# Running a dense head in 256-row pieces between the slots of a cross layer

**Trace summary.** One profiled execution on the slowest core, in us unless ns is written; L12 is line 12 of the kernel. 1 busy time (PEld: TensorE's weight loads), 2 busy tenths in 40 slices (PEclk: granted clock), 3 DMA queues, 4 the chain that ended last, 5 costly groups with the idle time before them and its releaser, 6 DMA issues.

```text
span 1262.3 us, 14286 instructions
## 1 busy us (share of the span) xinstructions
PE 1145.2 (91%) x5056; PEld 367.9 (29%) x5056; DVE 1111.7 (88%) x521; ACT 843.7 (67%) x894; POOL 917.1 (73%) x582
## 2 busy tenths in 40 slices
PE   0496989999999999999999999999999999999898
PEld 0321222322222232323322232323332232223243
DVE  0394979999899999999999999999999999999800
ACT  0475748686677677686767676777877676766342
POOL 7786788788888878887888878887888785444200
PEclk9997999999999999999999999999999999999999
DMA  2434364452537464553635473645535363633100
GB/s 50 135 120 140 132 190 155 146 183 79 152 140 203 146 189 157 146 197 99 183 105 177 140 205 141 193 156 145 198 109 170 106 180 135 205 136 109 41 6 1
DMA packets 88497, 176.68 MB, mean 140 GB/s; under 512 B 20741, under 2 KB 67589, under 8 KB 72281
## 3 DMA queue, kind: packets, MB, share of 16 engines
q1 hardware_dynamic: 72040, 171.53, 40.2%
q0 software_dynamic: 16384, 4.23, 4.2%
HBM read 156.28 MB, written 19.41 MB: 139 GB/s over the span
## 4 chain that ended last, share of the span: by engine, by line
DVE 34%; issue 15%; DMA 13%; PE 7%; ACT 3%; SPq 1%; DVEq 0%; ACTq 0%
DVE slot L446 30%; DMA rep_b<-rows_dram 13%; PE acc L522 3%; DVE z L456 2%; PE s_ps L613 1%; DVE z L463 1%; ACT s_sb L686 1%; ACT x_sb L674 1%; SPq L240 1%; PE x_ps L613 1%; PE tr L613 1%; SPq L262 1%; PE tr L603 0%; PE tr L605 0%; PE x_ps L605 0%
## 5 line engine op out<-in xcount | busy, mean ns | idle before, releaser
L522 PE MATMUL acc<-slot,w_sb 128*64 128x512 f32 x3840 | 873.1, 600 | 42.7 <-DVE slot L446 42.5
L382 POOL DMA_INDIRECT emb<-in_tbl,ids_sb x512 | 484.5, 946 | 152.8 <-issue 147.0
L522 PEld LDWEIGHTS acc<-slot,w_sb 128*64 128x64 f32 x3840 | 261.6, 137 | 643.0 <-issue 428.8
L403 POOL TENSOR_TENSOR pool_prod<-s_sb,rep_b 128x4096 f32<-128x4096 f32 x32 | 286.9, 8966 | 100.0 <-PE acc L522 79.1
L446 DVE TENSOR_TENSOR slot<-x_ps,rep_a 128x2048 f32<-128x2048 f32 x128 | 286.6, 2279 | 8.6 <-ACT x_ps L695 8.5
L446 DVE TENSOR_TENSOR slot<-x_ps,rep_b 128x2048 f32<-128x2048 f32 x128 | 286.4, 2277 | 0.0
L686 ACT ACTIVATE s_sb<-x_sb 32x1024 f32<-32x1024 f32 x256 | 270.1, 1055 | 5.0 <-ACT x_sb L674 0.8
L446 DVE TENSOR_TENSOR slot<-s_ps,rep_a 128x2048 f32<-128x2048 f32 x98 | 220.5, 2277 | 5.3 <-ACT squares L659 4.9
L522 PE MATMUL acc<-pool_prod,w_sb 128*64 128x512 f32 x768 | 176.3, 594 | 2.3 <-POOL pool_prod L403 2.3
L674 ACT ACTIVATE x_sb<-acc 64x512 f32<-64x512 f32 x256 | 151.2, 591 | 34.4 <-PE acc L522 31.5
L446 DVE TENSOR_TENSOR slot<-tr,rep_a 128x2048 f32<-128x2048 f32 x62 | 138.8, 2278 | 30.0 <-ACT tr L647 22.1
(11 more groups left out here) (61 smaller groups left out, 259.2 us busy)
## 6 DMA issues: line engine op xcount, KB each, us to landing
rep_b<-rows_dram SPq DMA_DIRECT2D x64, 1024.0 KB, 6.7
rep_a<-rows_dram SPq DMA_DIRECT2D x62, 1024.0 KB, 8.3
rows_dram<-x0t SPq DMA_DIRECT2D x128, 128.0 KB, 2.4
partner<-rows_dram SPq DMA_DIRECT2D x480, 32.0 KB
emb<-in_tbl,ids_sb POOLq DMA_INDIRECT x512
w_sb<-in_W SPq DMA_DIRECT2D x2, 512.0 KB
rows_dram<-x0t SPq DMA_DIRECT2D x32, 32.0 KB, 1.9
z_dram<-z SPq DMA_DIRECT2D x16, 64.0 KB
```

What stands on the lines that cost most here:

```text
L382: nc.gpsimd.indirect_dma_start(emb[i % 2][:, m, :], None, tables[m][:, :], bass.IndirectOffsetOnAxis(ap=ids_sb[:, i % IDS, m:m + 1], axis= ...
L403: nc.gpsimd.tensor_tensor(pool_prod[layer][:, :, :, :], s_sb[layer][:, :, :].unsqueeze(2).broadcast_to([P, 2, n, CH]), rep_tiles(s, t, n), ...
L522: last = nc.tensor.matmul(bank[H * c:H * c + H, :], weight, moving[:, c, :], start=start, stop=stop)
```

**Timings so far.**

| what | before |
|---|---|
| median of three launches | 1264.49 us |
| profiled launch, its time | 1264.11 us |
| profiled launch, its span | 1262.3 us |
| VectorE busy | 1111.7 us (88%) |
| TensorE busy, as modelled | 1145.2 us (91%) |
| ScalarE busy | 843.7 us (67%) |
| GpSimd busy | 917.1 us (73%) |
| VectorE, one slot product | 2279 ns (line 446, x_ps by rep_a) |
| ScalarE, one hidden tile of 128 by 512 (line 793) | 687 ns |
| mean granted TensorE clock | 0.99 |
| bytes moved by DMA | 176.68 MB |

**Computes.**

```python
e = stack([tbl_m[ids[:, m]] for m in range(32)], axis=1)      # (2048, 32, 16)
xk, outs = e, []
for W in (W0, W1, W2):                                        # (32, 32 or 64, 64)
    xk = relu(einsum('bmd,bhd,mhk->bkd', e, xk, W))           # (2048, 64, 16)
    outs.append(sum(xk, axis=2))                              # (2048, 64)
h = concatenate(outs + [dense_ctx], axis=1)                   # (2048, 208)
h = maximum(h @ W_top1 + b_top1, 0)                           # (2048, 512)
h = maximum(h @ W_top2 + b_top2, 0)                           # (2048, 256)
y = h @ W_top3                                                # (2048, 1)
```

**Patch.** The dense layers run in eight pieces of 256 batch columns. Of the first seven, the first hidden layer runs in steps 5, 9, ..., 29 and the second in steps 7, 11, ..., 31; each is cut in two halves that TensorE takes ahead of slots 1 and 3 of layer 2, with the third dense layer of the piece before put ahead of the second hidden layer's first half. All of them use the `tr` bank, which ScalarE empties at the end of the step. VectorE writes the sums of layers 0 and 1 straight into the operand `z_sub`; those of layer 2 are copied there by ScalarE. The eighth piece runs after the last step. The first and second weights share one buffer and are loaded anew for each piece. In the last step of layer 2, ScalarE keeps the step before's output (`keep_relu2`) after showing x and no longer ahead of it.

```diff
+NC = 2 * P
+SUBS = B // NC
+MLP1 = {4 * n + 5: n for n in range(SUBS - 1)}
+MLP2 = {4 * n + 7: n for n in range(SUBS - 1)}
...
+            def load_first_weights(n):
+
+                if n > 0:
+                    sp.wait_ge(mlp_full, second_units(n - 1))
+                sp.dma_start(z_sub[H:H + D, 1, :], dense_t[:, bass.ts(n, NC)]).then_inc(dense_in, 16)
+                sp.dma_start(wt1[0], w_top1[0:2 * H, :]).then_inc(wt1_in, 16)
+                sp.dma_start(wt1[1][0:H + D, :], w_top1[2 * H:, :]).then_inc(wt1_in, 16)
...
-                nc.vector.tensor_reduce(z01[:, :], relu01[:, :, :], AX.X, ALU.add).then_inc(z01_summed, 1)
+                nc.vector.tensor_reduce(z_sub[:, 0, bass.ts(i % 2, P)], relu01[:, :, :], AX.X, ALU.add).then_inc(z01_summed, 1)
...
+            def first_hidden(n, c):
...
+                for half in range(2):
+                    of = P * (2 * c + half)
+                    bank = tr[:, c, bass.ts(half, NC)]
+                    nc.tensor.matmul(bank, wt1[0][:, of:of + P], z_sub[:, 0, :], start=True, stop=False)
+                    nc.tensor.matmul(bank, wt1[1][0:H + D, of:of + P], z_sub[0:H + D, 1, :], start=False, stop=True)\
+                        .then_inc(mlp_full, 1)
+
+            def second_hidden(n, c):
...
+                for q in range(F1 // P):
+                    last = nc.tensor.matmul(tr[:, c, 0:NC], of[:, q, P * c:P * (c + 1)], h1[:, q, :],
+                                            start=(q == 0), stop=(q == F1 // P - 1))
+                last.then_inc(mlp_full, 1)
+
+            def to_y(n):
+
+                pe.wait_ge(mlp_out, second_units(n))
+                for q in range(F2 // P):
+                    last = nc.tensor.matmul(tr[0:1, 1, NC:2 * NC], wt3[:, q:q + 1], h2[:, q, :],
+                                            start=(q == 0), stop=(q == F2 // P - 1))
+                last.then_inc(mlp_full, 1)
...
+                    if layer == 2 and k in (1, 3):
+                        if after - 1 in MLP1:
+                            pe.wait_ge(slot_full, slots_end(0, min(after, STEPS - 1)))
+                            first_hidden(MLP1[after - 1], k // 2)
+                        elif after - 1 in MLP2:
+                            pe.wait_ge(slot_full, slots_end(0, min(after, STEPS - 1)))
+                            if k == 1 and MLP2[after - 1] > 0:
+                                to_y(MLP2[after - 1] - 1)
+                            second_hidden(MLP2[after - 1], k // 2)
...
-            pe.wait_ge(mlp_in, 16 * 3)
-            pe.wait_ge(z_early_in, 32)
...
+            last_sub = SUBS - 1
+            for c in range(2):
+                first_hidden(last_sub, c)
+            pe.wait_ge(mlp_out, first_units(last_sub))
+            to_y(last_sub - 1)
+            for c in range(2):
+                second_hidden(last_sub, c)
+            to_y(last_sub)
...
+            def move_z2(n):
+
+                act.wait_ge(z2_summed, n + 1)
+                if n > 0:
+                    act.wait_ge(mlp_full, first_units(n - 1))
+                for half in range(2):
+                    nc.scalar.activation(z_sub[0:H, 1, bass.ts(half, P)], z2[H * half:H * half + H, :], ACT.Copy)\
+                        .then_inc(z2_moved, 1)
+
+            def keep_h1(n):
+
+                act.wait_ge(mlp_full, first_units(n))
+                for t in range(F1 // P):
+                    nc.scalar.activation(h1[:, t, :], tr[:, t // 2, bass.ts(t % 2, NC)], ACT.Relu,
+                                         bias=b1_sb[:, t:t + 1]).then_inc(mlp_out, 1)
...
-                if s >= 2:
+                if 2 <= s < STEPS:
                     keep_relu2(s - 2)
...
+                if s in MLP1:
+                    move_z2(MLP1[s])
...
+                if s in MLP1:
+                    keep_h1(MLP1[s])
+                elif s in MLP2:
+                    keep_h2(MLP2[s])
+            keep_relu2(STEPS - 2)
             keep_relu2(STEPS - 1)
```

More of the change, by code:

```diff
@@ L42 @@
 F1, F2 = 512, 256
-NB = B // CH
+NC = 2 * P
+SUBS = B // NC
+MLP1 = {4 * n + 5: n for n in range(SUBS - 1)}
+MLP2 = {4 * n + 7: n for n in range(SUBS - 1)}
 ORDER = [(0, 0), (0, 1)]
@@ L68, in gathers_issued, with first_units, second_units @@
     return min(M * TILES, M // 2 * (s + 5) + min(AHEAD, max(0, 2 * (s - 3))))
+def first_units(n):
+    return 7 * n - min(n, 1) + F1 // P
+def second_units(n):
+    return 7 * (n + 1) - 1
 def row_field(r):
@@ L89, in cin @@
 def cin(nc, dense_t, ids, tables, w_top1, b_top1, w_top2, b_top2, w_top3, w0_pair, w0_swap,
-        w0_own, w1, w2, rows_dram, z_dram, out):
+        w0_own, w1, w2, rows_dram, out):
     ctx = ExitStack()
@@ L115, in cin @@
         relu2 = sb("relu2", [P, P, D])
-        z01 = sb("z01", [P, P])
+        z_sub = sb("z_sub", [P, 2, NC])
+        h1 = sb("h1", [P, F1 // P, NC])
+        h2 = sb("h2", [P, F2 // P, NC])
+        y_sb = sb("y_sb", [1, NC])
+        wt_sb = sb("wt_sb", [P, 2 * F1])
         z2 = sb("z2", [P, P])
@@ L127, in cin @@
         flat = [rep_a[n][:, :, :].rearrange("p a b -> p (a b)") for n in range(NA)]
[L128 to L135, removed]
+        wt1 = [wt_sb[:, F1 * n:F1 * (n + 1)] for n in range(2)]
+        wt2 = wt_sb[:, :].rearrange("p (t n) -> p t n", t=F1 // P)
+        wt2_last = rep_b[0][:, :, :].rearrange("p a b -> p (a b)")[:, 0:4 * F2].rearrange("p (t n) -> p t n", t=F1 // P)
         acc = [ps(f"acc{n}", [P, CH]) for n in range(2)]
@@ L153, in cin @@
         squares_of = [squares1 if s == 1 else squares for s in range(STEPS)]
-        mlp_banks = [bank[:, c, :] for bank in (tr, x_ps, s_ps) for c in range(2)]
         ids_in = [sem(f"ids_in{n}") for n in range(IDS)]
@@ L184, in cin @@
         z2_summed = sem("z2_summed")
-        z01_stored = sem("z01_stored")
-        z2_stored = sem("z2_stored")
-        mlp_in = sem("mlp_in")
+        z2_moved = sem("z2_moved")
+        dense_in = sem("dense_in")
+        wt1_in = sem("wt1_in")
         wt2_in = sem("wt2_in")
-        z_early_in = sem("z_early_in")
-        z_late_in = sem("z_late_in")
         mlp_full = sem("mlp_full")
@@ L290, in turned_rows, with load_second_weights, store_y @@
                 store_rows(2 * i + 1)
[L292 to L302, removed]
+            def load_first_weights(n):
[4 more added lines that the diff above has]
+                sp.dma_start(wt1[1][0:H + D, :], w_top1[2 * H:, :]).then_inc(wt1_in, 16)
+            def load_second_weights(n):
+                sp.wait_ge(mlp_full, first_units(n))
+                sp.dma_start(wt2, w_top2.rearrange("(t p) n -> p t n", p=P)).then_inc(wt2_in, 16)
+            def store_y(n):
+                sp.wait_ge(mlp_out, second_units(n + 1) if n < SUBS - 1 else second_units(n) + 1)
+                sp.dma_start(out.rearrange("(n c) o -> n (c o)", c=NC)[n:n + 1, :], y_sb[:, :]).then_inc(y_stored, 16)
             for i in range(IDS):
@@ L329, in _ @@
                     load_partner(s + 2)
[L330 to L333, removed]
+                if s % 4 == 0:
+                    load_first_weights(s // 4 - 1)
+                    if s >= 12:
+                        store_y(s // 4 - 3)
+                elif s % 2 == 0 and s >= 6:
+                    load_second_weights((s - 6) // 4)
                 if TURN_IN_SECOND.get(s, (0, 1))[1] == 0:
@@ L346, in _ @@
                     load_ids(s // 2 + IDS)
[L348 to L354, removed]
             sp.wait_ge(slot_full, x_slots_end(2, STEPS - 2))
             sp.wait_ge(pool_full[2], STEPS - 1)
[L357 to L368, removed]
+            sp.dma_start(wt2_last, w_top2.rearrange("(t p) n -> p t n", p=P)).then_inc(wt2_in, 16)
+            load_first_weights(SUBS - 1)
+            for n in range(SUBS - 3, SUBS):
+                store_y(n)
+            sp.wait_ge(y_stored, 16 * SUBS)
         @block.gpsimd
@@ L453, in sum01 @@
                 dve.wait_ge(relu01_kept[1], 2 * i + 2)
-                if i > 0:
-                    dve.wait_ge(z01_stored, 16 * i)
-                nc.vector.tensor_reduce(z01[:, :], relu01[:, :, :], AX.X, ALU.add).then_inc(z01_summed, 1)
+                if i >= 2:
+                    dve.wait_ge(mlp_full, first_units(i // 2 - 1))
+                nc.vector.tensor_reduce(z_sub[:, 0, bass.ts(i % 2, P)], relu01[:, :, :], AX.X, ALU.add).then_inc(z01_summed, 1)
             def sum2(j):
@@ L461, in sum2 @@
                 if j > 0:
-                    dve.wait_ge(z2_stored, 32 * j)
+                    dve.wait_ge(z2_moved, 2 * j)
                 nc.vector.tensor_reduce(z2[:, :], relu2[:, :, :], AX.X, ALU.add).then_inc(z2_summed, 1)
@@ L535, in take_bank @@
                 return acc[n % 2]
+            def first_hidden(n, c):
+                if c == 0:
+                    pe.wait_ge(z01_summed, 2 * n + 2)
+                    pe.wait_ge(z2_moved, 2 * n + 2)
+                    pe.wait_ge(dense_in, 16 * (n + 1))
+                    pe.wait_ge(wt1_in, 32 * (n + 1))
+                for half in range(2):
```

(37 more changed lines are left out.)

**Outcome.** Change in run time: -1.1%.

The kernel with the change takes 1251.86 us (median of four launches, 1249.04 to 1253.94) against 1265.04 us before in the same comparison. The ratio is 0.9889, with a 95% interval of 0.9875 to 0.9902: 13.2 us are gained, about half of what was forecast, and the time lies inside the stated range. The profiled launch took 1251.12 us, with a span of 1249.3 us.

The account below looks back on a forecast made before the run. The prediction took VectorE to bound the steps and mostly TensorE's dense layers to fill the tail: 1264.5 us, minus 41 for the tail, plus 17 for stalls, gives about 1240 us, range 1225 to 1255.

Parts of the forecast that it names:

- The tail: Dense work behind the last sum: 58 us before, about 16.5 us with one eighth left there, saving 41 us.
- The cost in the steps: Layer 2 of 14 odd steps: VectorE stalls about 0.9 us in seven, 1.8 us in the others, some 17 us.
- a passing lag: Slots in the steps: TensorE needs 1.72 us for a slot that VectorE makes in 2.2 us.
- Showing the last x first: Step 31: removes VectorE's 3.74 us wait, but TensorE, delayed by the last piece, should eat that.
- Evictions and reloads of the weights without a cost: Odd steps: ScalarE's 14 evictions fall where it waits for TensorE, weight loads where the queues have room.
- The way to the other side: Dense instructions: unhidden 0.19 us weight loads make each about 0.4 us, odd steps stall 3.2 us more; about 1285 us.

**Why the range held and the cost of the steps was too small.**

**The main cause of the outcome.** Moving seven eighths of the dense layers into the steps shortened what runs behind the last sum from 58.05 to 17.7 us, a gain of 40.3 us, and lengthened the steps by 27.3 us, because TensorE had less time to give than the dense matmuls take. In four steps of 138.47 us it was without work for 4.77 us by its modelled busy time, about 7.6 us by an estimate that takes the modelled ends off. The dense matmuls take 36 instructions of 0.215 us there and some 1.4 us for changes of shape, 9.1 us in all, and the four steps grew to 142.49 us. With those matmuls left out of the steps (each group of them replaced by one matmul of a single weight column on 8 batch columns), and every reload of weights from DRAM, eviction and wait of the change kept, four steps took 138.47 us again and the kernel 1225.33 us.

**That the range held** is owed to its width: 1251.86 us lies 3 us inside its upper end of 1255, and the gain was about half of the forecast one.

**The tail, forecast to save 41 us: right in its size.** It saved 40.3. What follows the last sum was put at 16.5 us and took 17.7, but two misses partly cancel there: its first hidden layer took 6.4 us where 4 were forecast, at a granted clock of 0.50 for most of it, and the other parts together took over 1 us less than forecast.

**The cost in the steps, forecast at 17 us: the step that failed.** The prediction had VectorE stall 0.9 us in steps with the first hidden layer and 1.8 in those with the second, at the slot behind the second dense half. That makes 18.9 us over seven steps of each kind, more than the 17 that went into the sum; 27.3 were measured. VectorE did stall at the slot ring, and won nothing back. But it waited behind both halves, 0.19 + 1.02 and 1.41 + 1.02 us, and each wait adds about 0.09 us, since a product behind a wait no longer overlaps the one before it (products in a row start 2.20 us apart, and one alone takes 2.29): 4.0 us in four steps. One part of the miss is that a dense half held TensorE for 2.06 us, read from the starts of the slot matmuls around it, and not for the 1.72 us of its eight instructions.

**The assumption under it.** The prediction priced a passing lag, slot by slot, from TensorE's 1.72 us for a slot against VectorE's 2.2, and took for granted that TensorE catches up before its lateness matters again. But TensorE does more than slots. The view of lines of the kernel before, in the four steps from 846.68 us:

```profile
L522 PE MATMUL acc<-pool_prod,w_sb 128*64 128x512 f32 x96 | 22.1, 594 | 0.0
```

GpSimd's products alone take 22.1 us there, most of the 0.48 us that each of 60 slots seems to leave. So TensorE doesn't catch up. With five slot buffers, for which layer 2 was given layer 1's weights to make room, the ring waits were all but gone, and VectorE waited for ScalarE to show the next x, which hung on TensorE: 3.0 us of waits in four steps where there were 3.6, and 1245.62 us. With the dense halves at later slots the kernel took 1246.45 us; in both of these kernels four steps take 141.79 us. With both halves in one late block it took 1243.47 us, with that block and five buffers 1241.58; here four steps take 141.11 and 141.10 us although VectorE waits in different places. TensorE is without work for 1.26 us in each of the four. With half of the matmuls in that late block four steps took 138.68 us.

A sum over TensorE's time fits these kernels, as an estimate with one term, the time that stays without work, known only from the runs. The dense work needs 9.1 us in four steps, the room was 7.6, and 1.51 us with 3 waits, 2.2 by the same count, stayed without work: 9.1 - 7.6 + 2.2 is 3.7 us, against 4.02 measured. For the one late block it gives 2.7 us (2.64 measured) and for half of the matmuls in it 0.2 (0.21 measured).

On which number shows that room, the Trainium skill, "Perfetto Trace Analysis", section "Identifying the Most-Contended Engine", says that matmul busy time is no good measure of how close TensorE is to its roofline, and points to the weight loads' busy share and to the work done. Here the measurement decides otherwise for the question of room: the weight loads were busy 41.78 of 138.47 us before, 30%, while the modelled matmul time, 97% of the stretch, told that little was left: 3.20 us more of it lengthened four steps by 0.21 us, and 6.15 us more by 2.64.

**Showing the last x first, forecast to be eaten by TensorE's delay: right.** VectorE's wait there fell from 3.74 to 1.29 us. VectorE's last product ended 25.7 us later than before and the last eviction behind TensorE started 27.3 us later, so the end followed TensorE.

**Evictions and reloads of the weights without a cost: right.** With the dense matmuls left out and both of these kept, four steps took 138.47 us, as before the change.

**The way to the other side, weight loads that don't hide: it did not come about.** Eight dense instructions took 1.93 us from their first weight load to the next slot load, 0.24 us each and not 0.4.

A change from 64-column to 128-column matmuls and back cost about 0.34 us: by the starts of the matmuls around a dense half, and by the busy times of kernels with two and with one such change per step (140.53 and 139.85 us in four steps).

**What to carry to other kernels.**

Before filling an engine's gaps with moved work, add up all of its own work over one full period of the schedule, and compare what is left with what is added; the waits of the busiest engine tell where a shortage shows, not how large it is. A wait that vanishes with a deeper ring can come back one dependency further on with most of its size (3.0 us of 3.6 here), so judge a remedy by the length of a period and not by the wait it removes. Moving a tail into a full pipeline can pay even beyond the room that is there: here 40.3 us were gained for 27.3 paid. With one late block, the second half of the dense matmuls lengthened the kernel by 15.6 us (1243.47 against 1227.89), while leaving it behind the last sum would cost some 20 us, half of 40.3, by an estimate that no run tested.

**What the runs showed of the hardware that was not expected.**

TensorE's clock in the new tail. The windows view of the kernel after, columns as before:

```profile
1226.00:1230.00 4.00, 1.14 (x6) 0.14 (x2) 0.73 (x1) 2.04 (x2) 0.00 (x0) 1.00 0.00 0
1230.00:1232.00 2.00, 0.00 (x0) 0.00 (x0) 1.56 (x1) 0.39 (x2) 0.00 (x0) 0.75 0.00 0
1232.00:1235.00 3.00, 2.67 (x6) 2.19 (x7) 0.00 (x0) 0.23 (x1) 0.00 (x0) 0.50 0.00 0
1235.00:1238.00 3.00, 3.00 (x9) 2.41 (x8) 0.00 (x0) 0.00 (x0) 0.00 (x0) 0.53 0.00 0
1238.00:1240.00 2.00, 0.74 (x4) 0.31 (x2) 0.00 (x0) 1.22 (x4) 0.00 (x0) 1.00 0.00 0
```

TensorE has nothing to do for 5.19 us while the last sum is made and moved; the granted clock falls to 0.50, that is 1.2 GHz of 2.4, and is back at 1.00 only as the first hidden layer of the last piece ends. So that layer took 6.4 us, from 1232.33 to its eviction at 1238.78, where 4 were forecast. In the kernel before, the dense layers started right behind the last slot at 1199.77 us, and the clock from there to 1250 us was 1.00.
